# Causal masking of a softmax: products onto the scores replaced by a GpSimd select on the probabilities

### What does this kernel compute?

```python
x = L0_attn_x                                   # (1, 2048, 128)
x = x + _L0_attn_ref(_layernorm(x), Wq, Wk, Wv, Wo)
x = x + _L0_ffn_ref(_layernorm(x), ...)         # 2 layers: windowed attention, gated feed-forward

def _L0_attn_ref(x, Wq, Wk, Wv, Wo):
    q, k, v = (x @ W.T).reshape(B, S, 16, 8) ...
    q, k = _rope(q, k)
    scores = einsum('bqhd,bkhd->bhqk', q, k) / sqrt(8)
    scores = where(triu(ones((S, S)), k=1), -inf, scores)
    attn = softmax(scores, axis=-1)
    return einsum('bhqk,bkhd->bqhd', attn, v).reshape(B, S, 128) @ Wo.T
```

### What was edited?

The steps' scores on the diagonal are no longer masked before the exponential. When the four exponentials of a diagonal step are done, GpSimd sets the masked entries of their first 128 columns to zero with `affine_select` on the probs buffer, and the values wait for that instead of for the exponentials. The masks in the units (for the row maxima) stay. DEPTH goes from 3 to 4, the plan gives diagonal values 1.3 us more and takes the mask out of its scores, and the copies of the output move to another place in ScalarE's order. In the earlier stage two semaphores are merged into one.

```diff
@@ -57,9 +57,9 @@
 SCORE_SCALE = 8.0
 KEYS = 2 * WIN
 RING = 4
-BANKS, UNIT, SLOT, DEPTH = 7, 0, 1, 3
+BANKS, UNIT, SLOT, DEPTH = 7, 0, 1, 4
 MOST_UNITS, MOST_SCORES, VALUES_SLACK, PREFER_UNITS = 4, 5, 1.4, 0.5
-TURN_LAG, ROWS_LAG, FILLED, FREED = 1.2, 3.5, 0.2, 0.15
+TURN_LAG, ROWS_LAG, FILLED, FREED, KEEP = 1.2, 3.5, 0.2, 0.15, 1.3
 
 
 class Plan:
...
@@ -70,6 +70,8 @@
                       for t in range(TPB * q, TPB * (q + 1)) for pair in (2 * g, 2 * g + 1)
                       for c in range(t // TPB + 1) for par in range(2)]
         self.steps = [(k, kt) for k, (q, g) in enumerate(CHUNKS) for kt in range(TPB * (q + 1))]
+        diagonal = [kt >= TPB * CHUNKS[k][0] for k, kt in self.steps]
+        self.diagonal = [sum(diagonal[:s + 1]) * diagonal[s] for s in range(len(diagonal))]
         self.steps_through = [sum(TPB * (q + 1) for q, g in CHUNKS[:k + 1]) for k in range(NC)]
         self.units_before = [[[] for j in range(4)] for s in self.steps]
         self.turn_after_unit, self.turn_after_scores = {}, {}
...
@@ -78,6 +80,23 @@
         self.turn_slot = []
         self.unit_bank, self.slot_bank, self.unit_prior, self.slot_prior = [], [], [], []
         self.lay()
+        self.copy_after_exps = self.place_copies()
+
+    def place_copies(self):
+
+        at, ended = {}, None
+        for s in range(len(self.steps)):
+            for j in range(4):
+                for n in self.units_before[s][j]:
+                    for done in self.values_after_unit.get(n, ()):
+                        assert ended is None or self.steps[done][1]
+                        ended = self.steps_through.index(done + 1) if done + 1 in self.steps_through else ended
+                if ended is not None:
+                    at[s, j], ended = ended, None
+                for done in self.values_after_scores.get((s, j), ()):
+                    assert ended is None or self.steps[done][1]
+                    ended = self.steps_through.index(done + 1) if done + 1 in self.steps_through else ended
+        return at
 
     def lay(self):
 
...
@@ -129,7 +148,9 @@
                 if kt == 0 and j == 0:
                     score_at = max(score_at, slot_end[self.turn_slot[k]] + ROWS_LAG)
             if len(values_end) < s and (len(values_end) < s - 1 or j >= 1):
-                values_at = max(pe, *rows, slot_end[self.score_slot[len(values_end)][3]] + FREED)
+                at = len(values_end)
+                kept = KEEP if self.diagonal[at] else 0.0
+                values_at = max(pe, *rows, slot_end[self.score_slot[at][3]] + FREED + kept)
             first = min(unit_at, score_at, values_at, turn_at)
             free_vector, free_scalar = back(max_end, 1) - first, back(slot_end, 1) - first
             values_now = values_at <= first + 0.1 and (min(free_vector, free_scalar) > VALUES_SLACK
...
@@ -169,7 +190,7 @@
             else:
                 off = max(0, kt - TPB * CHUNKS[k][0]) / TPB
                 last = par
-                pe = stream(score_at, par, 1 - off, kt >= TPB * CHUNKS[k][0])
+                pe = stream(score_at, par, 1 - off, False)
                 scored[par] += 1
                 self.par[s].append(par)
                 self.score_slot[s].append(len(slot_end))
...
@@ -229,7 +250,6 @@
     wqk = sb("wqk", [P, 4, D])
     wv = sb("wv", [P, D])
     mask_q = sb("mask_q", [P, 2, P], BF16)
-    mask_k = sb("mask_k", [P, 2, P], BF16)
     sel = sb("select", [P, 2, 3, 2, P], BF16)
     one = sb("one_rows", [P, 1])
     probs = sb("probs", [P, DEPTH, 2, 2, BLK])
...
@@ -511,6 +531,7 @@
     s_mrow = [sem(f"max_rows_in{i}") for i in range(2)]
     s_st = [sem(f"scores{par}") for par in range(2)]
     s_e, s_av, s_oc = sem("exps"), sem("values"), sem("out_copied")
+    s_kept = sem("causal_kept")
 
 
     plan = Plan()
...
@@ -564,14 +585,11 @@
                 q, g = CHUNKS[k]
                 pair, par = 2 * g + j // 2, plan.par[s][j]
                 off = max(0, kt - TPB * q) * P
-                diag = kt >= TPB * q
                 slot = plan.score_slot[s][j]
                 dst = ps[:, plan.slot_bank[slot], 0:BLK - off]
                 bank_free(plan.slot_prior[slot])
                 mm = pe.matmul(dst, ks[own_with_max(par), pair, kt // TPB, kt % TPB * P:(kt % TPB + 1) * P],
-                               qs[own_with_max(par), pair, q, off:BLK], start=True, stop=not diag)
-                if diag:
-                    mm = hide(dst[:, 0:P], par, mask_k)
+                               qs[own_with_max(par), pair, q, off:BLK], start=True, stop=True)
                 mm.then_inc(s_st[par], 1)
 
             def values(s):
...
@@ -579,7 +597,10 @@
                 k, kt = steps[s]
                 q, g = CHUNKS[k]
                 off = max(0, kt - TPB * q) * P
-                pe.wait_ge(s_e, plan.score_slot[s][3] + 1)
+                if kt >= TPB * q:
+                    pe.wait_ge(s_kept, plan.diagonal[s])
+                else:
+                    pe.wait_ge(s_e, plan.score_slot[s][3] + 1)
                 if kt == 0 and k >= 1:
                     pe.wait_ge(s_oc, k)
                 for j in range(4):
...
@@ -596,7 +617,7 @@
                     mm = pe.transpose(ps[0:8, plan.slot_bank[slot], j * P:(j + 1) * P], mtwo[:, k % 2, j, :], ident[:, :])
                 mm.then_inc(s_turn, 1)
 
-            pe.wait_ge(s_const, 16 * 5)
+            pe.wait_ge(s_const, 16 * 4)
             for s, (k, kt) in enumerate(steps):
                 for j in range(4):
                     for n in plan.units_before[s][j]:
...
@@ -645,16 +666,16 @@
                         if n in plan.turn_after_unit:
                             copy_max(plan.turn_after_unit[n])
                     exps(s, j)
+                    if (s, j) in plan.copy_after_exps:
+                        copy_out(plan.copy_after_exps[s, j])
                     if (s, j) in plan.turn_after_scores:
                         copy_max(plan.turn_after_scores[s, j])
-                if kt == 0 and k >= 1:
-                    copy_out(k - 1)
             copy_out(NC - 1)
 
         @block.gpsimd
         def _(pool):
 
-            for k in range(NC):
+            def split_max(k):
                 pool.wait_ge(s_mneg, TPB * (k + 1))
                 if k >= 1:
                     pool.wait_ge(s_two, 3 * k)
...
@@ -666,6 +687,28 @@
                 pool.wait_ge(s_two, 3 * k + 2)
                 pool.tensor_tensor(mtwo[:, k % 2, :, 4:8], mneg[:, k, :, :], mtwo[:, k % 2, :, 0:4],
                                    ALU.subtract).then_inc(s_two, 1)
+
+            def keep_causal(s):
+
+                k, kt = steps[s]
+                if kt >= TPB * CHUNKS[k][0]:
+                    pool.wait_ge(s_e, plan.score_slot[s][3] + 1)
+                    tile = probs[:, s % DEPTH, :, :, 0:P].rearrange("p a b q -> p (a b) q")
+                    pool.affine_select(tile, tile, [[0, 4], [1, P]], ALU.is_ge, 0.0, base=0, channel_multiplier=-1).then_inc(s_kept, 1)
+
+            for s, (k, kt) in enumerate(steps):
+                for j in range(4):
+                    for n in plan.units_before[s][j]:
+                        for done in plan.values_after_unit.get(n, ()):
+                            keep_causal(done)
+                        if n in plan.turn_after_unit:
+                            split_max(plan.turn_after_unit[n])
+                    for done in plan.values_after_scores.get((s, j), ()):
+                        keep_causal(done)
+                    if (s, j) in plan.turn_after_scores:
+                        split_max(plan.turn_after_scores[s, j])
+            for done in plan.values_left:
+                keep_causal(done)
 
         @block.vector
         def _(dve):
...
@@ -1587,7 +1630,6 @@
     c["identb"] = on_each_half(np.eye(P))
     ahead = np.where(np.arange(P)[None, :] > np.arange(P)[:, None], NEG, 0.0)
     c["mask_q"] = on_each_half(ahead)
-    c["mask_k"] = on_each_half(ahead.T)
     select = np.zeros((P, 2, 3, 2, P), f32)
     for r in range(P):
         odd, par, d = r % QUAD // (2 * DH), r // DH % 2, r % DH
```

More of the change, by code:

```diff
@@ L255, in first_attention @@
     s_dve, s_dstat = sem("dve_chain"), sem("stats_done")
-    s_pool, s_rstd = sem("pool_chain"), sem("rstd_done")
+    s_rstd = sem("rstd_steps")
     s_xn, s_xt, s_xtc = sem("xn_done"), sem("xt_turned"), sem("xt_copied")
@@ L294, in _ @@
                 sp.dma_start(dst[:, :], a[name]).then_inc(s_const, 16)
-            for dst, name in ((identb, "identb"), (mask_q, "mask_q"), (mask_k, "mask_k")):
+            for dst, name in ((identb, "identb"), (mask_q, "mask_q")):
                 sp.dma_start(dst[:, :, :], a[name]).then_inc(s_const, 16)
@@ L307, in inverse_deviation @@
                 pool.wait_ge(s_dstat, TPB * (g + 1))
-                pool.tensor_scalar(rstd[:, tiles], mv[:, tiles, 1], 1e-5, None, ALU.add).then_inc(s_pool, 1)
-                pool.wait_ge(s_pool, g + 1)
```

(4 more changed lines are left out.)

### Where does the old version spend its time?

One profiled execution on the slowest core, in us unless ns is written; L12 is line 12 of the kernel. 1 busy time (PEld: TensorE's weight loads), 2 busy tenths in 40 slices (PEclk: granted clock), 3 DMA queues, 4 the chain that ended last, 5 costly groups with the idle time before them and its releaser, 6 DMA issues. The chain is left out here.

```text
span 922.5 us, 20148 instructions
## 1 busy us (share of the span) xinstructions
PE 826.4 (90%) x7836; PEld 448.9 (49%) x7836; DVE 662.3 (72%) x1356; ACT 579.7 (63%) x1261; POOL 325.3 (35%) x271
## 2 busy tenths in 40 slices
PE   5768899999899999999986799999797699999897
PEld 2324433333323323344365467667664366677655
DVE  5768889899989999998026657775462577776553
ACT  3663475788488898888953677766222386766422
POOL 4420000000000000000017998985421998887231
PEclk9985888899889999999999999999799799999999
DMA  5000000000000000000033111112100011111001
GB/s 185 1 1 2 1 2 2 1 2 2 1 2 1 2 1 2 2 2 2 2 117 141 32 29 36 26 36 68 55 1 0 12 37 36 25 36 36 8 12 35
DMA packets 16946, 22.99 MB, mean 25 GB/s; under 512 B 2730, under 2 KB 10324, under 8 KB 16596
## 3 DMA queue, kind: packets, MB, share of 16 engines
q1 hardware_dynamic: 16852, 21.70, 8.3%
HBM read 12.26 MB, written 1.05 MB: 14 GB/s over the span
## 5 line engine op out<-in xcount | busy, mean ns | idle before, releaser
L678 DVE TENSOR_REDUCE max_part<-ps 128x1 f32<-128x512 f32 (+3 forms) x640 | 342.9, 603 | 24.7 <-PE ps L555 12.0
L634 ACT ACTIVATE probs<-ps 128x512 f32<-128x512 f32 (+3 forms) x640 | 289.5, 548 | 64.5 <-PE ps L571 36.2
L555 PE MATMUL ps<-k_stack,q_stack 48*128 48x512 bf16 (+3 forms) x640 | 166.4, 376 | 5.4 <-ACT probs L634 2.0
L571 PE MATMUL ps<-q_stack,k_stack 50*128 50x512 bf16 (+3 forms) x640 | 165.2, 366 | 6.3 <-DMA q_stack<-max_rows 3.8
L586 PE MATMUL ps<-probs,v_rows 128*32 128x512 f32 (+3 forms) x1280 | 154.1, 554 | 2.6 <-ACT early L640 1.6
L661 POOL CAST max_high<-max_neg 128x16 bf16<-128x16 f32 x16 | 3.2, 198 | 366.6 <-DVE max_neg L685 366.6
L1391 POOL TENSOR_TENSOR norms_l<-norms_l,minus_half 128x16 f32<-128x16 f32 x32 | 93.8, 2931 | 2.7
L1459 DVE TENSOR_TENSOR early<-ps,xpos_tab 128x1024 f32<-128x1024 f32 x32 | 39.2, 1225 | 75.4 <-ACT early L1273 70.5
L555 PEld LDWEIGHTS ps<-k_stack,q_stack 48*128 48x128 bf16 x640 | 48.9, 98 | 91.0 <-DVE max_part L678 43.7
L571 PEld LDWEIGHTS ps<-q_stack,k_stack 50*128 50x128 bf16 x640 | 47.7, 95 | 89.5 <-DVE max_part L678 38.2
L1383 POOL TENSOR_TENSOR early<-early 128x1024 f32<-128x1024 f32 x32 | 75.6, 2363 | 23.7 <-DVE early L1446 23.7
(11 more groups left out here) (122 smaller groups left out, 1368.0 us busy)
## 6 DMA issues: line engine op xcount, KB each, us to landing
v_shifted<-v_l SPq DMA_DIRECT2D x62, 130.0 KB, 2.3
early<-in_rope SPq DMA_DIRECT2D x4, 512.0 KB, 8.3
xpos_tab<-in_xpos SPq DMA_DIRECT2D x2, 1024.0 KB, 6.8
wqkv<-in_wqkv SPq DMA_DIRECT2D x2, 768.0 KB, 7.5
xpos_tab<-in_xpos SPq DMA_DIRECT2D x2, 768.0 KB, 9.6
x_rows<-in_x SPq DMA_DIRECT2D x4, 256.0 KB, 4.2
q_stack<-max_rows SPq DMA_DIRECT2D x64, 2.0 KB
out<-x_rows SPq DMA_DIRECT2D x4, 256.0 KB, 2.3
```

The lines of the kernel that those rows point to most:

```text
L555: mm = pe.matmul(dst, qs[own(par), pair, t // TPB, t % TPB * P:(t % TPB + 1) * P], ks[own(par), pair, c, 0:keys], start=True, stop=not diag)
L571: mm = pe.matmul(dst, ks[own_with_max(par), pair, kt // TPB, kt % TPB * P:(kt % TPB + 1) * P], qs[own_with_max(par), pair, q, off:BLK], st ...
L634: act.activation(probs[:, s % DEPTH, j // 2, par, 0:BLK - off], ps[:, plan.slot_bank[plan.score_slot[s][j]], 0:BLK - off], ACT.Exp, scale= ...
L678: dve.tensor_reduce(mpart[:, t % 2, 2 * par + pair % 2, c:c + 1], ps[:, plan.unit_bank[n], 0:width(n)], X_AXIS, ALU.max).then_inc(s_smr, 1)
```

### How long did it take before?

| what | before |
|---|---|
| median of 3 runs | 923.7 us (922.05 to 923.83) |
| the profiled execution, its own time | 924.34 us |
| its span | 922.5 us |
| PE / PEld busy | 826.4 us (90%) / 448.9 us (49%) |
| DVE busy | 662.3 us (72%) |
| ACT busy | 579.7 us (63%) |
| POOL busy | 325.3 us (35%) |
| granted TensorE clock, mean | 0.945 |

### What did the forecast say?

The prediction took TensorE and VectorE, both nearly full, to bound the first attention, with ScalarE full from 437 us. Of 15 us freed, 10 less 1.5 gives 8.5 us off 923.7, about 915 us, range 905 to 925.

### Faster or slower?

Run time went up by 0.54%.

| what | before | after |
|---|---|---|
| median of 7 runs | 923.7 us (919.93 to 924.09) | 928.17 us (925.5 to 929.72) |
| ratio, 95% interval | | 1.0054 (1.0034 to 1.0074) |
| the profiled execution, its own time / span | 924.34 / 922.5 us | 925.5 / 923.8 us |
| granted TensorE clock, mean | 0.945 | 0.935 |

The change made the kernel 0.5% slower. A ratio is worked out from all runs of both kernels, so it need not be the quotient of the two medians. The profiled execution after is the shortest of its seven, and its first attention happened to begin 3.0 us earlier (first row maximum at 68.2 us, before at 71.2), and the layers behind the attention took 1.5 us less than before, so its span hides most of the loss.

The account below looks back on a forecast made before the run.

Parts of the forecast that it names:

- TensorE freed of 512 mask products (15 us): First attention: 128 pairs of scores, masks costing about 0.12 us per pair, so 15 us of TensorE time goes.
- 1.5 us back for the last select: End of the first attention: the wait behind the very last diagonal step stays unhidden, about 1.5 us.
- TensorE and VectorE are both nearly full, so TensorE time is worth most of its length: First attention, 300 to 400 us: TensorE busy 98.18 us, VectorE 97.27; of 15 us freed, 10 counted as gained.
- the term of 10 us taken off the end: First attention: 10 of 15 us freed come off its end, by a smaller ScalarE backlog and fewer VectorE gaps.
- The two limits that the prediction named and then did not apply: First attention: VectorE at 97% from 300 to 400 us allows little; ScalarE full from 437 us, 31.96 of 33 us.
- A select takes about 1.3 us, and the fourth buffer and the later values hide it but for 1.5 us at the end.: Diagonal steps: 64 GpSimd selects between last exponential and value products, about 1.3 us each, hidden except about 1.5 us.
- The prediction's rival: 64 diagonal steps: selects take 2 us or more, TensorE stands 19 us against 15 saved, about 929 us; slower 0.21.

### Why was the prediction wrong?

The prediction was 915 us: TensorE freed of 512 mask products (15 us), two thirds of that off the end, and 1.5 us back for the last select. The kernel took 928.17 us against 923.7.

**Main cause: the freed TensorE time bought nothing, and the new order, laid to hide the selects, made the stretch behind the last row maximum longer.** Each run is set against runs of the kernel before on its own chip. With the mask products alone taken out of the kernel before, its scores left unmasked, it took 921.09 us against 921.95, a ratio of 0.9993 (0.9965 to 1.002). With selects in their place, in the unchanged order, 925.96 against 921.99, 1.0033 (1.0018 to 1.0048). With the new order, four buffers and the moved copies besides, 1.0054 (1.0034 to 1.0074); this last step, 0.2%, lies inside the intervals of the times.

The traces show where it went. The tail, from the last row maximum to the last output copy, took 35.1 us before, 33.9 without the mask products, 36.9 with selects in the old order, 40.7 in the changed kernel, and 40.1 in the changed kernel with the selects left out. So selects lengthen the tail in the old order, and in the changed kernel the order does, with or without them; the two prices don't add up. ScalarE's own work in the tail is 33.3 to 34.0 us in all of them. What grew is its waits for TensorE: 0.8 us without the mask products, 3.6 with selects in the old order, 7.5 in the changed kernel. In the kernel before they were 1.5 us. Its waits (us in total, times, longest one), and below them those of the changed kernel:

```profile
ACT probs L634 <- PE ps L571: 0.8, 2, 0.5
ACT early L640 <- PE ps L586: 0.5, 1, 0.5
ACT probs L634 <- PE ps L539: 0.2, 1, 0.2
```

```profile
ACT probs L655 <- PE ps L591: 6.3, 6, 2.2
ACT early L661 <- PE ps L607: 1.2, 1, 1.2
```

The tail is not the whole account. The layers behind it are the same in every kernel here and took 448.3 to 452.5 us in the eight profiles. Of the 6.7 us by which the profile with selects in the old order is longer than the one without mask products, 3.0 are in the tail and 3.5 behind it. And two of its twelve runs, with a mean clock of 0.946, took 920.81 and 921.55 us, no more than the kernel before; the other ten, at 0.931 to 0.938, took 922.98 to 927.88. How much of the selects' price in the old order is the lower clock, the runs don't separate.

**"TensorE and VectorE are both nearly full, so TensorE time is worth most of its length": this is the step that failed, the term of 10 us taken off the end.** It measured 0.9 us, and 3 us at the edge of its interval. A TensorE that shows 98.18 of 100 us busy was partly waiting. The page before said so in rows that the prediction passed over: the weight loads of the two score products stood idle 91.0 and 89.5 us, mostly until VectorE had taken a maximum or ScalarE an exponential and with it given back a PSUM bank, the memory that the products are written to. Without the mask products these waits were 18.7 us longer, near the 15 us that had been freed, and from 300 to 400 us TensorE still showed 97.24 us busy with 825 matmuls instead of 913. The Trainium skill says, in "Perfetto Trace Analysis" under "Identifying the Most-Contended Engine", that the matmul busy share is not a good measure of how close TensorE is to the roofline, and that the achieved share of its peak and the busy share of the weight loads are to be used in its place. The trace agrees: from 300 to 400 us the matmuls of the kernel before show 98.18 us busy, its weight loads 35.47.

**The two limits that the prediction named and then did not apply.** The row maxima on VectorE take 342.9 us by themselves, and its idle time before them was 24.7 us before and 24.5 without the masks: so it did not hang on the mask products. In the tail ScalarE's own work left little room: before, the stretch from 438.3 to 473.3 us held 33.68 us of it. 1.3 us were to be had there, and 10 were counted. The window of the kernel before from 437 to 470 us said this outright: ScalarE 31.96 of 33 us busy. A faster TensorE could have shortened the tail further only by moving exponentials ahead of the last maximum, and with the order fixed in the program it moved none: 85 exponentials were left behind the last maximum before, 85 without the mask products, 84 in the changed kernel.

**"A select takes about 1.3 us, and the fourth buffer and the later values hide it but for 1.5 us at the end."** The select took 0.635 us, half the figure taken from a two-input addition. In the old order TensorE waited for it in 7 places of the tail, 4.9 us together. Every step of the last two chunks is on the diagonal, so they have a select each, and ScalarE, full there, has no slack to give back. In the new order it is indeed hidden: TensorE's matmuls waited 0.3 us for selects (its weight loads 6.2 us, 6.5 together), and without them the tail was about as long (40.1 us). But the sum had no term for the new order itself, and with no select in it at all that order had a tail of 40.1 us where the old one without masks had 33.9. This is the second step that failed.

**The new wait.** Values come later in the new order, so the copy of a finished chunk stands 2 to 8 exponentials later on ScalarE in eleven of fifteen cases, and TensorE, in order, holds the next chunk's values until then. This is the kernel after, from 445 us:

```profile
445.31 0.43 PE L607 MATMUL ps<-probs,v_rows 128*32 128x128 f32 x8
...
445.67 0.39 PE L591 MATMUL ps<-q_stack,k_stack 50*128 50x512 bf16 x2
447.40 0.72 ACT L661 ACTIVATE early<-ps 128x512 f32<-128x512 f32 x1
447.88 0.74 ACT L655 ACTIVATE probs<-ps 128x512 f32<-128x512 f32 x1
...
448.27 1.93 PE L607 MATMUL ps<-probs,v_rows 128*32 128x512 f32 x8 [2.21 <-ACT early L661]
...
450.77 1.57 ACT L655 ACTIVATE probs<-ps 128x512 f32<-128x512 f32 x3 [2.16 <-PE ps L591]
```

The chunk's last values end about 445.7, its copy starts at 447.40, 1.7 us later, for it stands behind exponentials already in line. TensorE is idle 2.21 us; the next eight products take 1.93 us at half clock, where the same eight took 1.06 to 1.07; and then ScalarE, the engine that sets the tail, waits 2.16 us for scores. With the copy moved to right behind the exponentials of the next chunk's first step, the copy waits fell from 10.7 to 1.2 us and the tail from 40.7 to 36.6.

**Why that repair did not help the time.** The kernel with the nearer copy still took 1.0066 (1.0028 to 1.0104) times the kernel before: its units were 370.0 us long, with a granted clock of 0.53 and 0.50 from 415 to 425 us behind a wait of 0.89 us. That wait is for an exponential. The nearer copy made ScalarE stand 6.2 us ahead of its copies, where it had stood 1.2, and TensorE wait 4.4 us for exponentials ahead of its score products, where the changed kernel has no such wait of its matmuls. Without selects as well the ratio was 1.0049 (1.0022 to 1.0077), units 370.3 us. The four other profiles of the new order (near copy, with and without selects; late copy without selects; late copy with useless products in its waits) all have a dip of the clock in the units behind 300 us, at 320 or 415 us, and units of 369.2 to 370.3 us. The three with the old order have none there and units of 365.3 to 366.4; the two of them without mask products have a lesser one at 190 to 200 us (0.87 and 0.79), and it did not lengthen their units. The changed kernel's own profile, its shortest run, has none behind 300 us either (366.6); its other runs were up to 4 us longer. So most profiles of the new order have such a late dip and longer units; that the dip alone makes them longer is not shown. Which part of the new order brings it, the fourth buffer, the 1.3 us allowance or the missing mask in the plan, was not tried, and neither was an order laid for no masks and no selects at all.

**The way to the other side.** The prediction's rival had TensorE stand 0.3 us at each of 64 diagonal steps because a select takes 2 us, against 15 us saved, for 929 us. The time came out there by luck, for the mechanism did not: a select took 0.635 us, TensorE does not wait at most diagonal steps, and of the 15 us nothing that shows was saved.

### What carries over to other kernels?

Before counting time taken off an engine that shows 98% busy, look at what its weight loads wait for: here they waited for the consumers of its results, and the time taken off turned into more of that wait. A new hand-over between engines costs where a chain runs with no slack, here at the end of the stage, even if the added work is hidden everywhere else. An order laid to hide it has a price of its own, and belongs in the sum. When an in-order queue's work is moved later, check what else in the other queues was placed by it: here an output copy that came 1.7 us late stopped two engines. And before a difference of a few us is put down to one stretch, look at the stretches that the change leaves alone: here they differed by up to 4.2 us between profiles.

### What was not expected of the hardware?

The clock stood at half behind short waits of TensorE: behind 0.89 us of idle time it was 0.53 and 0.50 for two windows of 5 us, behind 2.21 us it was 0.50 from 448 to 454 us, and eight products took 1.93 instead of 1.06 us. The length of one wait doesn't decide it. In the old order without mask products waits of 1.05 us that ended at 461 and 466 us left the clock at 1.00. In the old order with selects, waits of 1.17 and 1.05 us that ended at 456 and 462 us did so too, and so did the next, of 1.14 us that ended at 468; behind one more of 0.58 us, which ended at 469.94, it was 0.60 from 470 to 471 and 0.50 then. With its wait filled by useless products, the tail of the changed kernel kept a clock of 1.00. And a masked select over 128x512 fp32 on GpSimd took 0.634 to 0.644 us, all 64 times, where an addition of that shape took 1.26 to 1.31.
